# Graph layer with mixing and routed feed-forward: ten weighted message rows summed by one VectorE reduction, receiver rows spread by ScalarE

## The diff under test

The message step becomes one reduction over the ten weighted rows, read with j innermost at a stride of 260 elements, which writes the sum straight to its destination in SBUF; TensorE's products by the identity and ScalarE's copy of the sum are gone. The receiver row's copy to PSUM moves from VectorE to ScalarE, into one of two banks that alternate, up to three chunks ahead, and the gathers of receiver rows count on semaphores of their own. The mask of foreign blocks is made for seven chunks in one instruction, in place in the table. Some semaphores are merged.

```diff
-                g.indirect_dma_start(XR[:, r, :], None, xr_tab[:, :],
-                                     bass.IndirectOffsetOnAxis(nidx[:, q:q + 1], 0)).then_inc(xl_here[r], 16)
+                if q >= 2:
+                    pool.wait_ge(xr_here[q % 2], 16 * (q // 2))
+                g.indirect_dma_start(XR[:, r, :], None, xr_tab[:, :],
+                                     bass.IndirectOffsetOnAxis(nidx[:, q:q + 1], 0)).then_inc(xr_here[q % 2], 16)
...
-            def take_sum(q):
-                act.wait_ge(sums, q + 1)
-                if q < QC - 2:
-                    act.wait_ge(o_stored[q % 2], 1 + 16 * (q // 2))
-                    to = oo[:, q % 2, :]
-                else:
-                    to = RH[:, q, 0:HID]
-                a.copy(to, ps[5 + q % 2][:, 0:HID]).then_inc(o_ready, 1)
+            def spread_target(q):
+                act.wait_ge(xr_here[q % 2], 16 * (q // 2 + 1))
+                if q >= 2:
+                    act.wait_ge(scores, q - 1)
+                a.copy(xr_ps[q % 2], XR[:, (q + 2) % RING, 0:HID]).then_inc(xr_act, 1)
...
+            spread_target(0)
+            spread_target(1)
             weigh(0, 0)
+            spread_target(2)
             weigh(1, 1)
             for u in range(QC):
-                take_sum(u)
+                if u + 3 < QC:
+                    spread_target(u + 3)
...
             # score(q)
-                dve.wait_ge(xl_here[r], 16 * (G + 1) * uses)
-                at.add(TT(pen[:, r, :], TAB[:, q, G:2 * G], ngf[:, q:q + 1].to_broadcast([128, G]), ALU.not_equal))
-                at.link(v.tensor_copy(xr_ps, XR[:, r, 0:HID]))
-                at.link(TT(msg, XL[:, r, :, 0:HID], xr_ps[:, None, :].to_broadcast([128, G, HID]), ALU.add))
+                if q % TABS == 0:
+                    now = slice(q, min(q + TABS, QC))
+                    at.add(TT(other[:, now, :], TAB[:, now, G:2 * G], ngf[:, now, None].to_broadcast([128, now.stop - q, G]), ALU.not_equal))
+                dve.wait_ge(xr_act, q + 1)
+                dve.wait_ge(xl_here[r], 16 * G * uses)
+                at.link(TT(msg, XL[:, r, :, 0:HID], xr_ps[q % 2][:, None, :].to_broadcast([128, G, HID]), ALU.add))
...
             # message(q)
-                x = XL[:, r, :, 0:HID]
+                if 2 <= q < QC - 2:
+                    dve.wait_ge(o_stored[q % 2], 1 + 16 * (q // 2))
+                to = oo[:, q % 2, :] if q < QC - 2 else RH[:, q, 0:HID]
                 dve.wait_ge(mul_act, q + 1)
-                TT(x[:, 0:5], x[:, 0:5], x[:, 5:10], ALU.add).then_inc(part_sums, 1)
+                RED(to, XL[:, r, :, 0:HID].rearrange("p j f -> p f j"), AXX, ALU.add).then_inc(sums, 1)
...
-            def sum_messages(q, e):
-
-                if q >= 2:
-                    pe.wait_ge(o_ready, 2 + q - 1)
-                pe.wait_ge(part_sums, q + 1)
-                chain(ps[5 + e % 2][:, 0:HID], [(ident[:, :], XL[:, (q + 2) % RING, j, 0:HID]) for j in range(G // 2)]).then_inc(sums, 1)
```

More of the change, by code:

```diff
@@ L162, in gps_layer @@
         TAB = sb("TAB", [128, QC, 2 * G], i32)
+        other = TAB[:, :, G:2 * G].bitcast(f32)
         XR = sb("XR", [128, RING, XRW])
-        pen = sb("pen", [128, RING, G])
         sc = sb("sc", [128, RING, G, H])
@@ L242, in gps_layer @@
         xl_here = [sem(f"xl_here{r}") for r in range(RING)]
-        scores = sem("scores"); exps = sem("exps"); mul_act = sem("mul_act"); part_sums = sem("part_sums"); sums = sem("sums"); o_ready = sem("o_ready")
+        scores = sem("scores"); exps = sem("exps"); mul_act = sem("mul_act"); sums = sem("sums")
+        xr_here = [sem("xr_here0"), sem("xr_here1")]; xr_act = sem("xr_act")
         o_stored = [sem("o_stored0"), sem("o_stored1")]
@@ L246, in gps_layer @@
         kv_dve = sem("kv_dve"); nk_act = sem("nk_act"); rk_ready = sem("rk_ready"); g_pe = sem("g_pe")
-        q_stored = [sem("q_stored0"), sem("q_stored1")]; ssq_sum = sem("ssq_sum"); nq_act = sem("nq_act")
+        q_stored = [sem("q_stored0"), sem("q_stored1")];
         ngm_ready = sem("ngm_ready"); ids_dve = sem("ids_dve"); ids_pe = sem("ids_pe"); seg_dve = sem("seg_dve"); seg_pe = sem("seg_pe")
@@ L269, in gps_layer @@
         out_stored = [sem(f"out_stored{i}") for i in range(4)]
-        xr_ps = ps[7][:, HID:2 * HID]
+        xr_ps = [ps[5 + i][:, 0:HID] for i in range(2)]
         att_ps = ps[7][:, 0:HID]
@@ L388, in store_sums @@
             def store_sums(q):
-                sp.wait_ge(o_ready, 2 + q + 1)
+                sp.wait_ge(sums, q + 1)
                 sp.dma_start(o_d[q], oo[:, q % 2, :]).then_inc(o_stored[q % 2], 16)
@@ L557, in _ @@
         def _(act):
-            for s in (half_act, lr_act, hT_act, w_act, o_ready, o_ready):
+            for s in (half_act, lr_act, hT_act, w_act):
                 act.sem_inc(s)
@@ L705, in _ @@
                     a.activation(hot[:, k, :], hot[:, k, :], ACT.Relu, scale=-1.0, bias=ones[:, 0:1]).then_inc(hot_ready, 1)
-            act.wait_ge(ssq_sum, 1)
-            a.activation(rq[:, :], rq[:, :], ACT.Sqrt).then_inc(nq_act, 1)
+            act.wait_ge(shift_ready, 2)
+            a.activation(rq[:, :], rq[:, :], ACT.Sqrt).then_inc(factor_act, 1)
             act.wait_ge(self_ready, 1)
@@ L985, in score @@
                 at.link(TT(s, s, XR[:, r, None, HID:HID + H].to_broadcast([128, G, H]), ALU.add))
-                at.link(STT(s, pen[:, r, :, None].to_broadcast([128, G, H]), -BIG, s, ALU.mult, ALU.add))
+                at.link(STT(s, other[:, q, :, None].to_broadcast([128, G, H]), -BIG, s, ALU.mult, ALU.add))
                 at.link(RED(mx[:, :], s.rearrange("p j h -> p h j"), AXX, ALU.max))
@@ L1066, in _ @@
             dve.wait_ge(kq_act, 4 * T)
-            TT(rq[:, :], ssq[:, :, 0], ssq[:, :, 1], ALU.add).then_inc(ssq_sum, 1)
+            TT(rq[:, :], ssq[:, :, 0], ssq[:, :, 1], ALU.add).then_inc(shift_ready, 1)
             dve.wait_ge(factor_act, 1)
@@ L1095, in scale_part @@
                 if q + 3 > QC - 2:
-                    dve.wait_ge(o_ready, 2 + QC)
+                    dve.wait_ge(sums, QC)
                 scale_sums(q, 3)
@@ L1106, in _ @@
                     add_slot(3 * i + k, k)
-            dve.wait_ge(nq_act, 1)
+            dve.wait_ge(factor_act, 2)
             at.link(TS(rq[:, :], rq[:, :], 1e-12, None, ALU.max))
@@ L1432, in segment_maxima @@
                 last.then_inc(seg_pe, 1)
-                sum_messages(QC - 2, QC - 2)
                 pe.wait_ge(seg_dve, 1)
@@ L1460, in _ @@
                     continue
-                for i, n in enumerate(mix_groups(u)):
+                for n in mix_groups(u):
                     mix(n)
[L1463 to L1466, removed]
             pe.wait_ge(kq_act, 4 * T)
```

## What the kernel has to compute

```python
def gnn(x, edge_index, rms_w, W_down, Wl, Wr, att, W_up):   # HID 256, H 4 heads, D 64
    x = x * rsqrt(mean(square(x)) + EPS) * rms_w
    x = x @ W_down
    xl = (x @ Wl).reshape(n, H, D)
    xr = (x @ Wr).reshape(n, H, D)
    msg = xl[src] + xr[dst]
    act = where(msg > 0, msg, NEG_SLOPE * msg)
    e = einsum('ehd,hd->eh', act, att)
    m = segment_max(e, dst)
    p = exp(e - m[dst])
    denom = segment_sum(p, dst)
    alpha = p / (denom[dst] + 1e-16)
    out = segment_sum(alpha[..., None] * xl[src], dst).reshape(n, HID)
    return out @ W_up

def mix(x, W_q, W_k, W_v):
    Q = l2norm(x @ W_q); K = l2norm(x @ W_k); V = x @ W_v
    return Q * (sum(K * V, axis=nodes) / C)

x = x + gnn(layernorm(x), ...) + mix(layernorm(x), ...)
x = x + ffn(layernorm(x), ...)
```

## The kernel as it stood

| | |
|---|---|
| time, median of 3 | 1306.63 us (1304.97 to 1307.65) |
| profiled execution, its own time | 1310.53 us |
| its span | 1308.7 us |
| PE / DVE / ACT / POOL busy | 1102.3 / 780.0 / 622.1 / 593.7 us |
| L485, gathers of sender rows, x420 | 429.3 us busy, 1022 ns each |
| L999, pair addition, x42 | 62.3 us busy, 1482 ns each |
| L1285, identity products, x420 | 122.7 us busy, 449 ns each |
| granted TensorE clock, mean | 0.895 |

### One profiled run, no edit

How to read it: one execution, slowest core, us unless ns; L and a number is a source line. 1 busy time by engine, 2 the same in 40 slices (tenths; PEclk the granted TensorE clock), 3 DMA queues, 4 the chain that set the end, 5 groups by cost and what they waited for, 6 DMA issues and landing times.

```text
span 1308.7 us, 13061 instructions
## 1 busy us (share of the span) xinstructions
PE 1102.3 (84%) x3269; PEld 606.6 (46%) x3269; DVE 780.0 (60%) x1129; ACT 622.1 (48%) x2215; POOL 593.7 (45%) x589
## 2 busy tenths in 40 slices
PE   2599447998988989997799897886999989899995
PEld 1488324444444445444345443332655556444442
DVE  4477367888788888888777974438444451111221
ACT  1333157777797777977689776551100000111110
POOL 4074277777777777777777730000000013222220
PEclk7699768999988989998899897557999989999998
DMA  6556453444434444344895555512233312322221
GB/s 185 161 174 205 147 175 106 126 127 125 124 107 125 127 125 124 109 128 126 269 303 167 175 142 169 181 59 81 105 100 101 100 48 64 110 75 82 81 78 47
DMA packets 78726, 168.96 MB, mean 129 GB/s; under 512 B 24386, under 2 KB 40962, under 8 KB 78663
## 3 DMA queue, kind: packets, MB, share of 16 engines
q0 software_dynamic: 41088, 88.34, 24.4%
q1 hardware_dynamic: 37575, 79.89, 18.4%
HBM read 135.35 MB, written 34.32 MB: 130 GB/s over the span
## 4 chain that ended last, share of the span: by engine, by line
PE 42%; POOL 20%; DVE 12%; issue 11%; DMA 7%; ACTq 3%; ACT 2%; SPq 1%; DVEq 0%; POOLq 0%
PE ps L1285 33%; POOL arena L485 19%; PE ps L1411 5%; DMA arena<-xl_tab,TAB 4%; DVE arena L981 2%; DVE arena L982 2%; DVE sc L983 2%; ACTq L699 2%; POOL XR L482 2%; ACT XR L703 2%; DMA arena<-in_L_mix_W_k_dram 1%; DVE arena L999 1%; PE ps L1504 1%; DMA xnT_d<-WT 1%; DMA arena<-x_d,inv 1%
## 5 line engine op out<-in xcount | busy, mean ns | idle before, releaser
L485 POOL DMA_INDIRECT arena<-xl_tab,TAB x420 | 429.3, 1022 | 128.0 <-issue 125.6
L1411 PE MATMUL ps<-WT,blk 128*125 128x512 f32 x960 | 426.6, 600 | 2.0 <-ACT WT L567 1.3
L644 ACT ACTIVATE arena<-arena,sc 128x64 f32<-128x64 f32 x1680 | 406.3, 334 | 1.4
L1411 PEld LDWEIGHTS ps<-WT,blk 128*125 128x125 f32 x960 | 183.6, 192 | 221.3 <-issue 215.5
L1285 PE MATMUL ps<-WT,blk 128*125 (+2 forms) x592 | 247.1, 574 | 8.5 <-DVE arena L1180 3.3
L1285 PE MATMUL ps<-arena,ident 128*128 128x256 f32 x420 | 122.7, 449 | 65.8 <-DVE arena L999 65.8
L1285 PEld LDWEIGHTS ps<-WT,blk 128*125 128x125 f32 x592 | 110.6, 191 | 130.3 <-issue 124.4
L1285 PEld LDWEIGHTS ps<-arena,ident 128*128 128x128 f32 x420 | 93.5, 227 | 105.6 <-issue 76.1
L981 DVE TENSOR_TENSOR arena<-arena,ps 128x2560 f32<-128x2560 f32 x42 | 118.5, 2821 | 1.4
L982 DVE SCALAR_TENSOR_TENSOR arena<-arena,ps 128x2560 f32<-128x2560 f32 x42 | 118.5, 2820 | 1.4
L983 DVE TENSOR_REDUCE sc<-arena 128x40 f32<-128x2560 f32 x42 | 118.4, 2820 | 1.4
(11 more groups left out here) (291 smaller groups left out, 1024.8 us busy)
## 6 DMA issues: line engine op xcount, KB each, us to landing
blk<-xnT_d SPq DMA_DIRECT2D x20, 500.0 KB, 5.4
WT<-in_L_ffn_w_dram SPq DMA_DIRECT2D x4, 2048.0 KB, 17.0
arena<-xl_tab,TAB POOLq DMA_INDIRECT x420, 2.8
o_d<-oo SPq DMA_DIRECT2D x40, 128.0 KB, 1.9
arena<-in_x_dram SPq DMA_DIRECT2D x5, 1000.0 KB
xnT_d<-WT SPq DMA_DIRECT2D x5, 1000.0 KB, 10.6
q_d<-wraw SPq DMA_DIRECT2D x10, 500.0 KB
arena<-q_d SPq DMA_DIRECT2D x10, 500.0 KB
```

What stands on the lines that cost most here:

```text
L485: g.indirect_dma_start(XL[:, r, j, :], None, xl_tab[:, :], bass.IndirectOffsetOnAxis(TAB[:, q, j:j + 1], 0)).then_inc(xl_here[r], 16)
L644: last = a.mul(m, m, sc[:, r, j, h:h + 1])
L1411: last = mm(ps[n % 3][0:PR, :], XB[i % 2][:, c, :], wt[:, w, c, half], start=c == 0, stop=c == KD - 1)
```

## Expected

GpSimd's gathers were taken to bound the edge stage: 42 x 11 x 1.25 = 578 us against about 610, with 3 us lengthening left and about 1 us less tail, so 30 to 31 us less. Predicted 1277 us, 1269 to 1294.

## On the chip

The edit cost 0.97% of the run time.

The changed kernel takes 1320.14 us (median of 4, 1319.03 to 1321.27) against 1307.14 us of the kernel before (median of 4): ratio 1.0097, 95% interval 1.0082 to 1.0112. It is slower by about 13 us, where 30 us less was forecast. The span of the profiled execution is 1318.6 us against 1308.7 us.

What follows compares the result with a forecast made beforehand.

Steps and rivals of the forecast that it cites:

- should take 2.82 us as the score's reduction does: Edge stage, VectorE: the one new reduction of 2560 elements takes 2.82 us, like the score's reduction.
- 13.3 us of work a chunk: Edge stage, VectorE after the change: gains 2.82 - 1.48 us, loses the copy's 0.41 us and the mask.
- GpSimd did set the pace before: Edge stage before: 462 gathers x (1.02 + 0.30) = 610 us, 14.5 us a chunk.
- The pair addition did hold the gathers: Edge stage: the two-input SBUF addition holds GpSimd back; without it gathers fall from 1.022 to 0.95 us, 33 us over 462.
- lengthening by small additions: Edge-stage gathers after the change: some lengthening by small additions stays, say 3 us.
- VectorE did keep up: Edge stage: VectorE must keep up, about 13.3 us a chunk against the new 13.8; waits may give back some microseconds.
- TensorE had room at a lower clock: TensorE gets more idle time and still has room at a lower granted clock; no size given.
- The rival sentence: Message reduction: ten rows read at a 1040-byte stride, perhaps twice as slow; slower had chance 0.07.
- The strongest way to slower: Strided reduction twice as slow: VectorE needs 16.1 us a chunk, 63 us more, 1370 us; slower 0.07.
- 5.3 against 1: Tail behind the last chunk: loses TensorE's sum, which offsets the longer reduction; about 1 us less.

## Afterwards

### Why the prediction was wrong

**The main cause.** The new reduction reads its ten rows at a stride of 1040 bytes and takes 4.74 us instead of the 2.82 us it was charged with. That fills VectorE: 98% busy from 450 to 550 us, one chunk in 14.95 us. When the reduction alone was made to read consecutive elements, it took 2.81 us, a chunk 13.69 us, and the kernel 1266.3 us instead of 1320.1. Reading at the same stride into 4 outputs instead of 256, the reduction took 4.74 us still, so it is the read and not the outputs. Advanced Engine Details and Errata of the Trainium skill, section Memory Cachelines, says that SBUF reads run at full rate while they stay in a 16-byte line and pay when each access goes to another. The traces agree: each element here lies in another line, at 4742 / 2560 = 1.85 ns an element against 2808 / 2560 = 1.10 ns. They don't test the size of 16 bytes.

**The step that failed.** The prediction said that the reduction "should take 2.82 us as the score's reduction does". It took the number over from another VectorE reduction by the count of elements, 2560; that one reads along the rows and the new one across them. The sum needed 1.9 us more a chunk, 81 us in all. The prediction gave VectorE 13.3 us of work a chunk against the 13.8 us that GpSimd's gathers would need; with 1.9 us more it is 15.2 us by that budget (14.95 us were measured), and VectorE set the pace instead of GpSimd.

**What was right.** GpSimd did set the pace before: its gathers followed one another at 0.30 us at all but one of the 41 changes of the buffer, and VectorE waited for them in 35 of 42 chunks. The pair addition did hold the gathers: those of sender rows fell from 1022 to 946 ns as it went away, and the strided reduction doesn't hold them. With the reduction over consecutive elements all gathers together, from the first one's start to the last one's end, took 577.8 us; 578 had been forecast, and 3 us more for lengthening by small additions, which came to less than 1 us. In that kernel VectorE did keep up, 96% busy, 13.1 us of a chunk's 13.69. TensorE had room at a lower clock: from 450 to 550 us it was 78% busy at a mean granted clock of 0.85 after the change, and 94% busy at 0.97 before. SBUF - State Buffer of the Trainium skill, section Who interferes with whom, has the rule: two SBUF inputs on VectorE hold off a GpSimd instruction that reads SBUF, and on this chip a reduction never contends. The traces agree on both. They don't agree with a remark in the same section, that such an addition left a DMA unstalled, for a reason marked there as inferred: the gathers that it caught took up to 2.18 us instead of 0.95.

**Where the time went.** A chunk took 14.71 us before (from the first score's addition of 2560 elements at 172.3 us to the last's at 775.4, over 41) and 14.95 us after (176.6 to 789.6): about 10 us. These additions also begin 4.3 us later, since the first receiver copy stands in ScalarE's queue behind the transposed rows of the value weights. From the last of them to the end it is 533.3 us before and 529.0 us after, which gives some 4 us back. The sum is the 9.9 us between the spans; the medians of the timed runs differ by 13, since the profiled execution before took 1310.5 us, 3 us above its median.

**The rival sentence.** The strongest way to slower was the right one, a reduction slowed by its stride. It was priced at twice the duration and 1370 us; it came at 1.68 times and 1320 us. "Slower" had a chance of 0.07, and a result within 2% of the kernel before, which 1320 us is, had 0.03. No row showed a strided read of this length, so nothing bore these chances out; a test of such a read alone was what the forecast lacked.

**What the two small parts gave.** These are the receiver row's copy, moved to ScalarE, and the mask, made for seven chunks at once. The prediction used them only to lighten VectorE. With the old message sum put back and these two parts kept, the kernel took 1292.4 us, 15 us less than before, with VectorE waiting for data in 35 of 42 chunks. About 12 us of it came from the gathers: the two parts moved the pair addition against them, and every gather that begins inside the addition ends 0.82 us behind its end, so one caught later waits less. With a VectorE copy of 0.43 us added in each chunk, ahead of the addition, the gathers lost 9.6 us of this again and the kernel took 1303.4 us. The 6 us that went behind the chunk sums stayed gained with that copy, so they aren't due to where the addition falls. So the change lost more than its 13 us: its reduction cost 28 us beside the message sum that it replaced (1320.1 against 1292.4).

**What stays open.** With the reduction over consecutive elements the kernel was 11 us faster than even the forecast by the timed runs, and 15 us by the spans of the profiled executions. By the spans about 6 us lie in the gathers (34.7 us less from the first sender gather to the last, where 29 had been forecast), 4 us between the last gather and the end of the chunk sums (5.3 against 1), and 5 us behind them. All changed kernels are 5 to 6 us faster behind the chunk sums, 2 to 3 us of it in the slots and 3 to 4.5 us between the last store to x_d and the first scattered output; no run took that apart, nor the receiver copies from the masks. No run gave this reduction a third stride, between 4 and 1040 bytes, so where the cost begins isn't shown. A cheap form of the sum over the ten rows themselves was not tried.

### What to carry to other kernels

A row's duration may be taken over to a new instruction only if the operation, the size and the order of reading agree: check the innermost stride of every large operand. When the engine that sets the pace is relieved, work out what the next one needs with the slowest plausible price of the new work; here 1.9 us a chunk turned a gain of 3% into a loss of 1%. Where a queue of gathers sets the pace, a VectorE addition of two SBUF operands costs by where it falls among the gathers, so even work off the path changes the time.

### What the runs showed of the hardware

- A VectorE float32 reduction of 128 x 2560 elements from SBUF takes 2.81 us over consecutive elements and 4.66 to 4.82 us at an innermost stride of 1040 bytes, with 256 outputs or with 4. The last one, at 812.93 us, took 4.76 us with ScalarE's weighting already over.
- An indirect gather issued by GpSimd that begins while VectorE adds two SBUF operands (128 x 1280 elements, 1.48 us) takes until 0.82 us after that addition's end, 2.18 us at most; this held within 0.01 us for 39 gathers in each of three traces, the earliest begun 0.12 us into the addition. Those that began before the addition, or within 0.02 us of its start, weren't held by it. The few of them that took 0.99 to 1.00 us had begun during one of the additions of 0.2 us on two SBUF operands just ahead, and ended 0.83 us behind that one's end. The additions of an SBUF and a PSUM operand, 2.82 us each, held none.
- One more VectorE instruction of 0.43 us a chunk, on PSUM alone and on an engine with idle time in most chunks, made a kernel about 10 us slower, by shifting such an addition.
